# Strassen differences moved to VectorE, weights prepared first, sums started earlier

## The edit

- The weights are loaded first (`in_W`, `out_W`, then the gates), turned and combined unscaled, and scaled as they are written to 16 bits, with one scale per gate matrix in place of one per 128 of its columns. `x` comes second, in eight transfers in place of four; three quarters of its normalisation go to ScalarE.
- The tiles of `adj` come in the order 0-3, 8-11, 4-7, 12-15. The sums of step 0 start from tile 4 on, interleaved with turning the tiles, and four groups are done in that stage in place of three.
- `diag_row` goes from VectorE to GpSimd. The differences T1 to T4 go from GpSimd (16 operations of 4,096 numbers per partition) to VectorE (64 of 1,024): five ahead of each split of groups 4 to 15 and four in the first two chunks.
- At the end of a step three products go ahead of the turns 9 and 10 of the new state.

```diff
-GROUPS0 = [(p, d, q, f) for p in range(2) for d in range(2) for q in (1, 0) for f in range(FT)]
+GROUPS0 = [(p, d, q, f) for p in range(2) for d in range(2) for q in ((0, 1) if p + d == 0 else (1, 0))
+           for f in range(FT)]
-ROWS = [h * HALF + t for t in range(HALF) for h in range(2)]
+ROWS = [0, 1, 2, 3, 8, 9, 10, 11, 4, 5, 6, 7, 12, 13, 14, 15]
...
         @block.gpsimd
-            def differences(d, p):
-                pieces = [x_piece(d, p, k) for k in range(7)]
-                link(nc.gpsimd.tensor_tensor(pieces[T3], pieces[X22], pieces[X12], ALU.subtract, saturate=False))
-                link(nc.gpsimd.tensor_tensor(pieces[T2], pieces[T3], pieces[X11], ALU.add, saturate=False))
-                nc.gpsimd.tensor_tensor(pieces[T4], pieces[X21], pieces[T2], ALU.subtract, saturate=False)
...
+            def diag_row(i):
+                it = ROWS[i]
+                pos = PER_CHUNK * ORDER.index(it // PER_CHUNK) + it % PER_CHUNK
+                pool.wait_ge(adj_cast, i + 1)
+                nc.gpsimd.tensor_scalar(deg[:, 0, tile_cols(0, it // 2, it % 2)], ident16[:, :],
+                                        deg_col[:, pos:pos + 1], None, ALU.mult).then_inc(diag_in, 1)
...
-            pool.wait_ge(adj_cast, TILES)
-            differences(1, 0)
-            pool.wait_ge(adj_t_ready, TILES)
-            differences(0, 0)
-            last_difference(0, 0)
-            last_difference(1, 0)
-            differences(0, 1)
-            differences(1, 1)
-            last_difference(0, 1)
-            last_difference(1, 1)
+            pool.wait_ge(ident16_ready, 1)
+            pool.wait_ge(c_ready, 1)
+            for i in range(TILES):
+                diag_row(i)
             combine_state(0)
...
         @block.vector
+            BUILD = []
+            for p in range(2):
+                for d in range(2):
+                    BUILD += [(d, p, k, i) for k in (T3, T2, T4) for i in range(4)]
+                BUILD += [(d, p, T1, i) for d in range(2) for i in range(4)]
+            built = [0]
+            made = {}
+
+            def build(count):
+                for d, p, k, i in BUILD[built[0]:built[0] + count]:
+                    piece = [x_piece(d, p, j)[:, 2 * i:2 * i + 2, :] for j in range(7)]
+                    if k == T1:
+                        if i == 0:
+                            dve.wait_ge(sum0_done, 4 if p + d == 0 else 8 * p + 4 * d + 2)
+                        ins = nc.vector.tensor_tensor(piece[T1], piece[X12], piece[X11], ALU.subtract, saturate=False)
+                        if i == 3:
+                            ins.then_inc(x_built, 1)
+                        continue
+                    if k == T3:
+                        ins = nc.vector.tensor_tensor(piece[T3], piece[X22], piece[X12], ALU.subtract, saturate=False)
+                    elif k == T2:
+                        dve.wait_ge(dve_chain, made[d, p, T3, i])
+                        ins = nc.vector.tensor_tensor(piece[T2], piece[T3], piece[X11], ALU.add, saturate=False)
+                    else:
+                        dve.wait_ge(dve_chain, made[d, p, T2, i])
+                        ins = nc.vector.tensor_tensor(piece[T4], piece[X21], piece[T2], ALU.subtract, saturate=False)
+                    chain[0] += 1
+                    ins.then_inc(dve_chain, 1)
+                    made[d, p, k, i] = chain[0]
+                built[0] += count
...
                     else:
                         keep_part(K, n - 2)
+                        if K < 2:
+                            build(1)
...
             split_state(0)
+            dve.wait_ge(adj_cast, TILES)
+            dve.wait_ge(x_turned, 2 * CHUNKS)
+            dve.wait_ge(own_w_split, 3)
             for g in range(4, 8):
+                build(5)
                 split_uv0(g)
             dve.wait_ge(deg_ready, 2 * CHUNKS)
             chunk(0)
             chunk(1)
             for g in range(8, 16):
+                build(5)
                 split_uv0(g)
...
         @block.tensor
-            for i in range(8, TILES):
-                turn_adj(i)
-                sum_columns(i - 2)
-                for k in range(12 * (i - 8), 12 * (i - 7), 4):
-                    group0(k // 32, k % 32, k % 32 + 4)
+            for i in range(4, TILES):
+                turn_adj(i)
+                if i < 7:
+                    turn_x(2 * (i - 3))
+                    turn_x(2 * (i - 3) + 1)
+                elif i == 7:
+                    pe.wait_ge(state_first, 2 * CHUNKS)
+                to = 32 * (i - 3) // 3
+                for k in range(summed, to):
+                    if k == 64:
+                        pe.wait_ge(adj_t_ready, 8)
+                    group0(k // 32, k % 32, k % 32 + 1)
+                summed = to
+                for j in range(columns, min(2 * (i - 6), i + 1)):
+                    sum_columns(j)
+                    columns = j + 1
...
             for t in range(1, STEPS):
                 product(t, 0, 0, "P1", FRONT)
+                product(t, 0, 0, "P5", FRONT)
+                product(t, 0, 0, "P2", ALL)
                 turn_left(t - 1, 9)
-                product(t, 0, 0, "P5", FRONT)
                 turn_left(t - 1, 10)
-                product(t, 0, 0, "P2", ALL)
                 product(t, 0, 1, "P1", FRONT)
```

More of the change, by code:

```diff
@@ L138, in gnn_kernel @@
             "p (c t k n) -> p c t k n", c=2, t=HALF, k=7)
[L140 to L147, removed]
+        xs = Xv[:, :, :, :, :].rearrange("p c t k n -> p (c t) (k n)")[:, :, 4 * CHUNK:4 * CHUNK + 4 * D].bitcast(F32)
+        w_area = [Xu[:, p, 4:7, :].rearrange("p k n -> p (k n)").bitcast(F32) for p in range(2)]
+        wst = [w_area[0][:, 0:6 * D], w_area[0][:, 6 * D:12 * D], w_area[1][:, 0:6 * D]]
+        wst = [w.rearrange("p (m k) -> p m k", m=FT) for w in wst]
+        inw = w_area[1][:, 6 * D:10 * D].rearrange("p (s k n) -> p s k n", s=2, k=FT)
         top_diag16 = Lp[:, LO, S4, 0, :]
@@ L444, in combined, with take_turned @@
[L444 to L455, removed]
+            def take_turned(q):
+                b = TURN_W_BANKS[q]
+                act.wait_ge(w_turned, q + 1)
+                nc.scalar.activation(rwt[:, :, :, q * D:(q + 1) * D].rearrange("p s k (m n) -> p m (s k) n", m=FT),
+                                     psum[:, b:b + 2, :].rearrange("p m (j n) -> p m j n", n=P),
+                                     ACT.Copy).then_inc(rwt_ready, 1)
@@ new lines, in combined, with own_weights @@
+            def combined(q):
+                b = COMBINED_BANKS[q]
+                act.wait_ge(w_combined, q + 1)
+                act.wait_ge(sigma_ready, 1)
+                nc.scalar.activation(W16[:, HI, q, 0:4, :].rearrange("p k n -> p (k n)"),
+                                     psum[:, b:b + 2, :].rearrange("p b n -> p (b n)"), ACT.Copy,
+                                     scale=sigma[:, q:q + 1]).then_inc(wc_hi, 1)
+            def own_weights(q):
+                act.wait_ge(own_w_turned, q + 1)
+                act.wait_ge(sigma_ready, 1)
+                nc.scalar.activation(W16[:, HI, q, 4:6, :].rearrange("p k n -> p (k n)"), bank[OWN_W_BANKS[q]],
+                                     ACT.Copy, scale=sigma[:, q:q + 1]).then_inc(own_w_hi, 1)
@@ L457, in first_left, with first_norm @@
+            def first_norm(c):
+                act.wait_ge(norms_ready, 1)
+                for j in range(4 * c, 4 * c + 4):
+                    ins = nc.scalar.activation(xs[:, j, :], xs[:, j, :], ACT.Relu, bias=shift0[:, j:j + 1],
+                                               scale=rstd[:, j:j + 1])
+                ins.then_inc(h0_scaled, 1)
             def first_left(i):
                 f, h, piece = FIRST_LEFT[i]
-                act.wait_ge(h0_ready, CHUNKS)
+                act.wait_ge(h0_ready, 1)
+                act.wait_ge(h0_scaled, 2 * h + 1)
@@ L534, in switch_on @@
                 nc.scalar.activation(dst, b, ACT.Tanh if q == H else ACT.Sigmoid,
-                                     bias=gate_b[:, u:u + 1], scale=inv[:, u:u + 1]).then_inc(gate_on, 1)
+                                     bias=gate_b[:, u:u + 1], scale=inv[:, q:q + 1]).then_inc(gate_on, 1)
             def split_rs(K, f):
@@ L597, in chunk @@
                 switch_on(K, 5)
[L599 to L602, removed]
+            take_turned(0)
+            take_turned(1)
+            take_turned(2)
+            first_norm(1)
+            first_norm(2)
+            first_norm(3)
+            combined(0)
+            combined(1)
             cast(0)
-            for i in range(2):
-                combined(i)
+            first_left(0)
+            first_left(1)
             cast(1)
-            for i in range(2, 4):
-                combined(i)
+            first_left(2)
+            first_left(3)
             cast(2)
+            combined(2)
             cast(3)
[L611 to L615, removed]
+            for q in range(3):
+                own_weights(q)
```

(216 more changed lines are left out.)

134 lines of the change are left out of this document (40 added, 94 removed).

## What the kernel has to compute

```python
h = maximum(layernorm(x), 0)                      # x: 2048 x 256
Af = adj.astype(float)                            # adj: 2048 x 2048, 0 or 1
state = h
for _ in range(5):
    s_in, s_out = state @ in_W.T + in_b, state @ out_W.T + out_b
    a_in, a_out = Af @ s_in, Af.T @ s_out
    a = concatenate([a_in, a_out, state])
    r, z = sigmoid(a @ r_W.T + r_b), sigmoid(a @ z_W.T + z_b)
    h_hat = tanh(concatenate([a_in, a_out, r * state]) @ h_W.T + h_b)
    state = (1 - z) * state + z * h_hat
x = x + tanh(state @ o1_W.T + o1_b) @ o2_W.T + o2_b
h = maximum(layernorm(x), 0)
s = where(adj.sum(1) > 0, Af @ h[:, 0], 0)
x = x + maximum(h @ w_self.T + s[:, None] * w_neigh.sum(1), 0)
```

## Where the time went without the edit

| | |
|---|---|
| Time, median of 3 runs | 1211.13 us (1209.31 to 1211.81) |
| Profiled execution | 1212.04 us, span 1210.3 us |
| Busy of the span | PE 1110.3 (92%), DVE 651.3 (54%), ACT 353.3 (29%), POOL 175.0 (14%) |

### Profiler output for the unedited kernel

The page is one execution under the profiler, slowest core; times in us unless marked ns, Lnnn a source line. Parts: engine busy times, 40 slices in busy tenths (PEclk is TensorE's granted clock), DMA queues, the critical chain, the costliest instruction groups (busy, mean ns, idle before and its releaser), DMA issues.

```text
span 1210.3 us, 13668 instructions
## 1 busy us (share of the span) xinstructions
PE 1110.3 (92%) x5749; PEld 553.4 (46%) x5749; DVE 651.3 (54%) x949; ACT 353.3 (29%) x521; POOL 175.0 (14%) x73
## 2 busy tenths in 40 slices
PE   2885396899999999999999999999999999999997
PEld 2752142344544444544444454444445444444466
DVE  5759858721761571474265267237327625614777
ACT  3570121210322332232222233223223223222354
POOL 0019669124000000200000010000020000001200
PEclk8877598899999999999999999999999999999998
DMA  8370000000000000000000000000000000003001
GB/s 304 140 279 1 0 1 1 1 1 1 1 1 1 1 1 1 1 1 1 1 1 1 1 1 1 1 1 1 1 1 1 1 1 1 1 1 110 1 1 71
DMA packets 9917, 28.02 MB, mean 23 GB/s; under 512 B 2304, under 2 KB 3968, under 8 KB 7808
## 3 DMA queue, kind: packets, MB, share of 16 engines
q1 hardware_dynamic: 9856, 27.14, 6.1%
HBM read 25.04 MB, written 2.10 MB: 22 GB/s over the span
## 4 chain that ended last, share of the span: by engine, by line
PE 64%; DVE 27%; ACT 7%; issue 1%; DMA 1%; SPq 0%; DVEq 0%; ACTq 0%
PE psum L1291 31%; PE psum L1309 20%; PE psum L1224 7%; DVE psum L916 4%; DVE psum L915 4%; DVE work L905 3%; DVE work L840 3%; ACT psum L534 3%; DVE state_t L934 2%; DVE Lp L947 2%; ACT work L534 1%; DVE work L927 1%; DVE psum L922 1%; ACT work L541 1%; DVE psum L941 1%; DVE state_t L942 1%
## 5 line engine op out<-in xcount | busy, mean ns | idle before, releaser
L1309 PE MATMUL psum<-work,W 128*128 128x512 f16 x2160 | 474.5, 381 | 17.4 <-DVE work L905 17.4
L1309 PEld LDWEIGHTS psum<-work,W 128*128 128x128 f16 x2160 | 212.3, 98 | 270.2 <-issue 22.2
L1291 PE MATMUL psum<-Xu,Lp 128*128 128x512 fp8e4 x896 | 202.4, 386 | 0.0
L1291 PE MATMUL psum<-Xv,Lp 128*128 128x512 fp8e4 x896 | 197.3, 379 | 0.0
L1291 PEld LDWEIGHTS psum<-Xu,Lp 128*128 128x128 f16 x896 | 89.1, 99 | 106.8 <-issue 6.7
L1291 PEld LDWEIGHTS psum<-Xv,Lp 128*128 128x128 f16 x896 | 87.8, 98 | 103.9
L534 ACT ACTIVATE psum<-psum,gate_b,inv 128x512 f32<-128x512 f32 x80 | 60.1, 751 | 243.6 <-DVE psum L916 243.6
L389 POOL TENSOR_TENSOR work<-work 128x512 f32<-128x512 f32 x16 | 20.2, 1264 | 752.5 <-ACT work L480 752.5
L915 DVE SCALAR_TENSOR_TENSOR psum<-work,c_gate,psum 128x512 f32<-128x512 f16 x120 | 89.7, 748 | 25.7 <-PE psum L1309 25.7
L916 DVE SCALAR_TENSOR_TENSOR psum<-work,c_gate,psum 128x512 f32<-128x512 f16 x120 | 90.7, 756 | 4.2
L888 DVE TENSOR_TENSOR work<-psum,work 128x512 f32<-128x512 f32 x16 | 11.1, 691 | 138.6 <-PE psum L1291 138.6
(11 more groups left out here) (164 smaller groups left out, 931.6 us busy)
## 6 DMA issues: line engine op xcount, KB each, us to landing
work<-adj_dram SPq DMA_DIRECT2D x16, 1024.0 KB, 8.1
Xv<-x_dram SPq DMA_DIRECT2D x8, 512.0 KB, 8.3
out_dram<-Xv SPq DMA_DIRECT2D x8, 256.0 KB, 2.1
Xu<-L_gnn_r_W_dram SPq DMA_DIRECT2D x1, 768.0 KB, 4.5
Xu<-L_gnn_z_W_dram SPq DMA_DIRECT2D x1, 768.0 KB, 6.0
Xu<-L_gnn_h_W_dram SPq DMA_DIRECT2D x1, 768.0 KB, 7.4
Xv<-L_gnn_o_W_dram SPq DMA_DIRECT2D x2, 256.0 KB, 3.5
Xu<-L_gnn_in_W_dram SPq DMA_DIRECT2D x1, 256.0 KB, 7.7
```

Source lines behind the costliest of these rows:

```text
L1291: last = mm(bank[SET_BANKS[d][b]], Lp[:, part, piece, i, :], moving(d, p, right, i), start=(fresh and i == 0 and part == HI), stop=(i == H ...
L1309: last = mm(b, W16[:, wp, q, k, m * P:(m + 1) * P], src, start=(first and i == 0 and j == 0), stop=(final and i == len(kts) - 1 and j == 2))
```

## Timing with the edit

Faster: a run takes 5.0% less time than it did.

The changed kernel takes 1150.04 us (median of 4 runs, 1148.73 to 1152.2) against 1210.41 us before: ratio 0.9502, 95% interval 0.9483 to 0.9522. The profiled execution has a span of 1147.3 us in place of 1210.3.

The account below looks back on a forecast made before the run. Where the change acts it saw no engine at its peak: GpSimd's differences stretched VectorE's operations while TensorE was almost idle. 1211 - 37 - 15 - 6 = 1153 us, the later sums adding nothing; range 1135 to 1174.

Parts of the forecast that it names:

- The time to the first gates: From the start to the first gates: with GpSimd's stretching gone, they come near 145 us instead of 182, minus 37 us.
- The first chunk: First chunk of gates: two updates and a state split lose about 18 us of stretching, two differences add 2.3; minus 15.
- The forty differences beside the later sums: Beside the remaining sums: 40 differences and eight splits on VectorE, 52 us, fit under 55.25 us and cost nothing.
- The step ends: End of each step: waits are 8.1 us over four steps; products moved ahead of them cover most, minus 6 us.
- The strongest way to a slower kernel: One-byte differences at 2.5 us each add 27 us before first gates, overrun sums by 51: about 1231 us; slower 0.03.

## Looking back

### Why the prediction was right

It forecast 1153 us, and 1150 were measured. The main cause is the one that it named: in the kernel before, long GpSimd instructions (7.5 us each) held up short VectorE instructions until they ended. With the differences moved from GpSimd to VectorE and nothing else changed, the kernel took 1169.96 us against 1211.79, 41.8 us less, and five scalings of an identity in the opening went from 21.66 us to 1.07. Of the rest, 17 to 18 us belong to the reordered step end, which alone took the kernel to 1193.49 us (18.3 less) and on top of the moved differences to 1153.24 (16.7 less), and about 3 to the new opening, with which the kernel took 1150.42. These shares hold for that order: with all of the change but the differences, which stayed on GpSimd, the kernel took 1178.39 us, so that moving them last was worth 28.4 us, and the new opening, beside differences that are still on GpSimd, is worth about 15.

Term by term:

- **The time to the first gates** was put at 37 us less and was 34.9 less (181.91 to 146.98 us). The size and the reason held: the stall of TensorE between 104 and 140 us went, the state split behind TensorE's first sums began at 120.3 us, where the forecast had 118 to 120, and 20 differences and four splits on VectorE came in its place, 25 us of the chain. What the prediction did not separate is how little of this the new opening brings once the differences are moved. It starts the sums 16 us earlier and puts a fourth group of them beside the tiles. But the scale waits for the column sums of the last tile, and the state split (the state written as two 16-bit parts) waits for the degrees, which stand behind two more groups in either order. With the differences moved alone, the split began at 123.78 us; in the changed kernel at 120.32. The group saved on TensorE lies in a stretch in which TensorE waits for VectorE.
- **The first chunk** was put at 15 us less and was 16.3 less: the two updates and the state split are back to 0.69, 0.69 and 1.41 us.
- **The forty differences beside the later sums** were to cost nothing, since 52 us fit under 55.25 us; that stretch and the chunks around it became 5.4 us longer. One difference came out as estimated (1.135 us, estimate 1.15). The step that failed is that VectorE would run undisturbed: GpSimd's four state sums, which used to run after the differences at 291 us, now start at 199 us, just as VectorE begins the forty, and stretch the first four from 4.68 to 7.83 us and the fifth from 1.23 to 2.29. The forty differences and eight splits then take 55.0 us and TensorE waits 4.1 us for them. With those sums cut to 16 of 512 columns they took 50.9 us, the wait was gone, and the kernel took 1144.32 us. Two more differences in the second chunk (2.3 us) lie on its chain as well; the prediction counted only the two in the first chunk.
- **The step ends** were put at 6 us less and gave 17.1 in the profile and 18.3 with that part alone. That covering the waits pays was right; the size was wrong, because the prediction counted only the largest group of recorded waits (8.1 us over four step ends) and took some of that off. Three of the four step ends show more: behind waits of 0.51 and 2.02 us TensorE's granted clock had a mean of 0.67 over the next 16 products, which took 5.14 us in place of 3.46. The reordered kernel records no wait there and keeps the full clock: each of these three steps became 4.75 us shorter, and the first, whose clock had not fallen, 3.1.

The strongest way to a slower kernel was one-byte differences at 2.5 us each, a price that no row gave. They took 1.135 us, undisturbed; while GpSimd's sums ran beside them, the first four took 1.94 each.

That the total came out 3 us from the forecast is in part chance: two terms missed by 5.4 and 11.1 us in opposite directions.

### What to carry to other kernels

Look at the same instruction in two stretches: if it takes 0.3 us in one and some 4 us in another, and its end coincides with the end of an instruction on another engine, the cost is in that other engine's instruction length. Then moving the work to the engine that it holds up can pay, even if that engine has less time to spare; and what is still left on the other engine needs a place where its partner is not on the chain. A short wait of TensorE costs more than its own length where the granted clock falls behind it, so its price is read from the products after it. And what a part of a change is worth can depend on which other parts are there: measure it alone and as the last one.

### What the runs showed of the hardware that was not expected

- The stretching works in both directions: the four state sums on GpSimd took 1.27 us each in the kernel before and 2.13 to 2.25 us beside VectorE's differences in the changed kernel (GpSimd's timeline, the first sum before and the first two after):

```profile
291.47 1.27 POOL L380 TENSOR_TENSOR work<-state_t 128x512 f32<-128x512 f32 x1
```

```profile
199.02 2.17 POOL L379 TENSOR_TENSOR work<-state_t 128x512 f32<-128x512 f32 x1 [119.85 <-DVE state_t L968]
201.15 2.25 POOL L380 TENSOR_TENSOR work<-state_t 128x512 f32<-128x512 f32 x1
```

- A difference of one-byte numbers took 1.135 us for 1,024 on VectorE and 7.47 us for 4,096 on GpSimd, that is 1.87 us for as many: VectorE was 1.6 times as fast at it.
- After idling of some 2.5 us in two pieces, the granted clock fell in three step ends and not in the first, with the same waits (0.52 and 2.02 us there). What decided between them no run here shows.
